# Gated cross-attention, causal attention and mixture of experts: one head's turning ahead of the next quad's scores on TensorE (two heads' in the last attention)

### What is the reference?

```python
scores = jnp.einsum('bqhd,bkhd->bhqk', q, k) * HEAD_DIM ** (-0.5)
scores = jnp.where(causal[None, None], scores, jnp.finfo(scores.dtype).min)
attn = jax.nn.softmax(scores, axis=-1)
ctx = jnp.einsum('bhqk,bkhd->bqhd', attn, v).reshape(B, S, N_HEADS * HEAD_DIM)
x = x + ctx @ wo
```

### What does the change do?

In each quad the turning of the first head is put ahead of the next quad's scores; in the last attention the turnings of the first two heads are. The other turnings stay behind the scores, each where it was. No instruction is added or removed, and no other engine's order changes.

```diff
                         keep_warm(1)
+                    first = 2 if s == B else 1
+                    if att:
+                        for a in range(first):
+                            turn(b, HG * q + a)
                     if att and q + 1 < NQ:
                         scores(b, q + 1)
                     if s == B:
                         keep_warm(2)
                     for a in range(HG):
-                        if att:
+                        if att and a >= first:
                             turn(b, HG * q + a)
```

### What does the profiler show before the change?

How to read it: one execution, slowest core, us unless ns; L and a number is a source line. 1 busy time by engine, 2 the same in 40 slices (tenths; PEclk the granted TensorE clock), 3 DMA queues, 4 the chain that set the end, 5 groups by cost and what they waited for, 6 DMA issues and landing times.

```text
span 1926.8 us, 26809 instructions
## 1 busy us (share of the span) xinstructions
PE 1553.0 (81%) x9216; PEld 1185.3 (62%) x9216; DVE 1179.3 (61%) x1730; ACT 887.9 (46%) x1973; POOL 809.6 (42%) x809
## 2 busy tenths in 40 slices
PE   5246877777967778777769787899999999999995
PEld 2234544555645555545547455778788899999973
DVE  4689658887578886589863343333332566656545
ACT  4443446664356663566641573121211466666510
POOL 0595135552256541366532121144321455655544
PEclk8555986888967898968888997999999999999997
DMA  5620001210101110001101112722120577777464
GB/s 196 234 77 22 23 6 33 61 45 28 40 22 50 50 39 29 11 28 55 45 23 66 56 40 80 314 83 93 50 71 1 197 251 252 250 249 261 153 236 158
DMA packets 92374, 191.56 MB, mean 99 GB/s; under 512 B 8704, under 2 KB 25600, under 8 KB 88912
## 3 DMA queue, kind: packets, MB, share of 16 engines
q1 hardware_dynamic: 87120, 173.07, 26.0%
q0 software_dynamic: 5120, 16.78, 2.6%
HBM read 136.21 MB, written 53.61 MB: 99 GB/s over the span
## 4 chain that ended last, share of the span: by engine, by line
PE 42%; DVE 5%; issue 5%; ACT 3%; POOL 3%; DMA 0%; DVEq 0%; ACTq 0%; SPq 0%; POOLq 0%
PE scores L528 21%; PE bank L528 12%; POOL yab L1947 2%; PE scores L647 1%; PE bank L675 1%; PE bank L592 1%; DVE YA L1396 1%; ACT EX L1051 1%; PE bank L839 1%; PE bank L660 1%; DVE HS L1386 1%; PE bank L702 1%; ACT PT L1059 1%; DVE nm L1438 1%; ACT bank L1016 1%
## 5 line engine op out<-in xcount | busy, mean ns | idle before, releaser
L1796 POOL TENSOR_TENSOR GB<-DU,BB 128x512 f32<-128x512 f32 x256 | 326.8, 1289 | 127.1 <-DVE HS L1386 68.1
L592 PE MATMUL bank<-ident,HS 128*128 128x128 f32 x896 | 185.3, 343 | 173.0 <-DVE YA L1396 118.6
L1386 DVE TENSOR_TENSOR_SCAN HS<-bank,GB 128x512 f32<-128x512 f32 x224 | 273.7, 1222 | 48.4 <-ACT bank L1016 23.9
L592 PEld LDWEIGHTS bank<-ident,HS 128*128 128x128 f32 x896 | 125.1, 172 | 222.7 <-DVE YA L1396 157.8
L1016 ACT ACTIVATE bank<-DL,aneg 128x512 f32<-128x512 f32 x224 | 154.9, 692 | 132.1 <-DVE HS L1386 130.8
L1396 DVE SCALAR_TENSOR_TENSOR YA<-bank,Ct,YA 128x512 f32<-128x512 f32 x224 | 165.0, 737 | 28.4 <-PE bank L592 26.3
L1059 ACT ACTIVATE PT<-bank 128x128 f32<-128x128 f32 (+3 forms) x256 | 110.8, 433 | 113.8 <-PE bank L660 112.5
L528 PE MATMUL scores<-xth,wgh 128*128 128x256 f32 x552 | 158.1, 286 | 2.1 <-DVE fa L1682 1.2
L528 PE MATMUL scores<-xth,wgl 128*128 128x256 f32 x552 | 156.1, 283 | 0.0
L528 PE MATMUL scores<-xtl,wgh 128*128 128x256 f32 x552 | 156.1, 283 | 0.0
L660 PE MATMUL bank<-ident,EX 128*128 128x128 f32 x640 | 129.5, 303 | 24.6 <-ACT PT L1059 23.3
(11 more groups left out here) (245 smaller groups left out, 3849.0 us busy)
## 6 DMA issues: line engine op xcount, KB each, us to landing
wgr<-wffn_in SPq DMA_DIRECT2D x108, 384.0 KB, 6.3
wdr<-wffn_in SPq DMA_DIRECT2D x81, 256.0 KB, 3.4
BB<-b_scratch SPq DMA_DIRECT2D x64, 256.0 KB, 3.2
xg<-V SPq DMA_DIRECT2D x1, 11776.0 KB, 38.8
xr<-xg SPq DMA_DIRECT2D x23, 512.0 KB, 5.7
yg<-ysb SPq DMA_DIRECT2D x23, 512.0 KB, 6.2
hah<-hhd SPq DMA_DIRECT2D x5, 1024.0 KB, 5.9
hal<-hhd SPq DMA_DIRECT2D x5, 1024.0 KB, 8.0
```

The lines of the kernel that those rows point to most:

```text
L592: mm = nc.tensor.transpose(state_bank(s, q)[:, et * P:(et + 1) * P], HS[:, n % 2, et, tt * P:(tt + 1) * P], ident[:])
L1386: nc.vector.tensor_tensor_scan(HS[:, n % 2, et, :], decay_bank(s, k), GB[:, k % 4, :], 0.0, ALU.mult, ALU.add).then_inc(scan_done, 1)
L1796: nc.gpsimd.tensor_tensor(GB[:, k % 4, :], DU[:, et, :], BB[:, n % 2, :], ALU.mult).then_inc(gb_ready, 1)
```

### How fast was the old version?

| | |
|---|---|
| median of 3 runs | 1927.52 us (1926.82 to 1930.18) |
| the profiled execution | 1928.64 us, its span 1926.8 us |
| busy: PE, DVE, ACT, POOL | 81%, 61%, 46%, 42% |
| mean granted clock of TensorE | 0.863 |
| first and last exponential of the attentions | 277.1 us, 1170.9 us |
| row maxima (64), 1 to 4 key blocks | 681 to 2292 ns |

### What happened to the run time?

The edit cost 0.57% of the run time.

The changed kernel takes 1940.02 us, median of 5 runs (1938.8 to 1944.28), against 1927.52 us; the ratio is 1.0057 with a 95% interval of 1.0044 to 1.0070, so it is slower by 8.5 to 13.5 us. The profiled execution spans 1938.2 us, 11.4 us more.

The account below looks back on a forecast made before the run. The prediction took each quad's cycle of weighing, scores, row maxima, exponentials and copies as the bound. Last attention 5 us, plus 10 and 1 beside the scan, gave +16 us, 1943.5 us; it predicted 1943 us, between 1926 and 1957.

Parts of the forecast that it names:

- No idle time to win at the scores: Between weighing and scores, TensorE waits for exponentials only three times, 19.9 us in all, at round starts; little to fill.
- The turning lies beside the cycle, and moved into it delays the maxima: First heads' turning runs during VectorE's maxima; moved ahead of scores, two turnings of 0.49 us delay three-block maxima about 1.0 us.
- Last attention, +5 us: Last attention, 16 quads: maxima about 1.0 us later with three blocks, less small gains and quads held by output product; +5 us.
- gains in the first quads: Last attention, quads with one key block: ScalarE's copies end later than the maxima, so a small gain was expected.
- Beside the scan, +11 us: Rounds with a scan: 21 quads where VectorE waited for scores lose 0.5 us each, 10 us; 27 others 0.05 each, 1 us.
- The way to the other side: Earlier first copy brings ScalarE's decay and exponentials earlier, some 0.2 us in each of 64 quads: 1915 us; faster by over 0.2%: 0.2.

### Why was the prediction right, and which of its terms were not?

**The outcome, and its cause.** The forecast was 1943 us, slower by 16, of which 5 in the last attention and 11 beside the scan; measured 1940.02 us, slower by 12.5 (8.5 to 13.5 by the interval of the ratio). In the traces, 4.1 us are lost in the rounds with a scan and 7.1 us in the last attention. Of the 7.1, only 1.6 are the new order itself; about 5.5 are TensorE's clock, which fell to half for 3.4 us four times where it had stayed full before. With filler matmuls in TensorE's gaps, the same changed order kept full clock and took 103.4 us there instead of 108.9 (101.8 before), and the whole kernel came from 1.0057 to 1.0022 of the time before. So the chief single cause of the measured slowdown in the traces is the clock, and the prediction had no clock in it. That its sum came near was luck: one term was too large, and an unseen one took its place.

**No idle time to win at the scores: right.** The prediction saw little for the change to fill: TensorE's wait for exponentials ahead of the scores was three times, 19.9 us in all, at round starts. The change took most of it away (2.6 us, three times), as the first turning now takes the same wait, and nothing came of that.

**The turning lies beside the cycle, and moved into it delays the maxima: right, with the wrong size.** The cycle is that of the prediction: weighing, next scores, row maxima, exponentials and copies. In a quad of three key blocks at full clock, weighing and scores started 1.38 us apart before (1120.79 to 1122.17) and 2.02 us apart after. Here is that place in the changed kernel's timeline:

```profile
1124.32 0.33 PE L671 MATMUL bank<-ident,rib 128*128 128x128 f32 x1 [0.77 <-ACT PT L1063]
...
1125.60 0.82 PE L660 MATMUL bank<-ident,EX 128*128 128x128 f32 x6
...
1126.34 0.93 PE L647 MATMUL scores<-QK 32*128 32x384 f32 x8
...
1127.64 1.76 DVE L1442 TENSOR_REDUCE nm<-scores 128x4 f32<-128x1536 f32 x1 [0.98 <-PE scores L650]
```

The prediction took two turnings of 0.49 us, 1.0 us. But 0.49 us is the record of three transposes from the start of the first to the end of the last; two turnings back to back have a record of 0.82 us, and push the scores away by only 0.64. The Trainium skill (TensorE: Matmul & The Clock Gate, sections Single matmul latency and Back-to-back issue gap) keeps the latency of one matmul apart from the distance between two; the trace agrees, 0.64 against 0.98.

**Last attention, +5 us: 7.1 measured, and mostly for another reason.** The order costs 1.6 us there at full clock and with filler in the gaps (103.39 against 101.82), with gains in the first quads as forecast: the four with one key block took 17.1 us against 18.0, the first eight 42.6 against 43.4. Of those 0.8 us about 0.2 are clock: the kernel with the change in the last attention alone, which had 6.8 us at half clock at the start like the kernel before (the changed kernel had 3.4), took 42.8. The other 5.5 us are the clock. What each half-clock stretch costs shows in the last attentions of all the kernels tried, first to last row maxima:

| half-clock stretches from the fifth quad on | old order | changed order |
|---|---|---|
| none | 101.8, 101.8, 101.9 | 103.4 |
| one | 103.9 | 105.6 |
| two | 105.1 | 106.7 |
| three | | 107.1 |
| four | 108.2 | 108.9 |

Each number is one kernel's trace, with or without filler. From none to four it is 1.4 to 1.6 us a stretch ((108.9 - 103.4) / 4 and (108.2 - 101.8) / 4). Of the 108.2, 105.1 and 103.9 us, 0.5 to 0.6 us lie ahead of the fifth quad; from there on the old order too has 1.4 us a stretch ((89.6 - 83.8) / 4). Across the table, the order is worth 0.7 to 1.7 us.

**Why the clock fell.** Every one of these stretches, in all kernels of the table, began from 0.2 us before to 1.4 us after TensorE took up work after a wait for ScalarE's copies before the weighing. The moved turnings made that gap longer. These are TensorE's weight loads for two of the weighings, the kernel before first and then the changed one:

```profile
1127.87 0.14 PEld L671 LDWEIGHTS bank<-ident,rib 128*128 128x128 f32 x1 [2.08 <-ACT PT L1059]
1162.53 0.14 PEld L671 LDWEIGHTS bank<-ident,rib 128*128 128x128 f32 x1 [2.72 <-ACT PT L1059]
1132.04 0.17 PEld L671 LDWEIGHTS bank<-ident,rib 128*128 128x128 f32 x1 [2.88 <-ACT PT L1063]
1172.31 0.14 PEld L671 LDWEIGHTS bank<-ident,rib 128*128 128x128 f32 x1 [3.73 <-ACT PT L1063]
```

2.08 us became 2.88 in the same quad, 2.72 became 3.73; as I read the order, TensorE has less left to do behind the scores and the copies come later. In the six kernels with filler, only two half-clock stretches began in the filled quads, both behind a gap of 2.97 us that had stayed open, and none behind the gaps left at 0.1 to 2.5 us. The Trainium skill (TensorE: Matmul & The Clock Gate, section What's actually happening) says that the clock is set by how busy the array has been of late, and the traces agree. But length isn't all. With the change beside the scan alone, the last attention's order and gaps were those of before (2.08, 1.66, 2.72 us at the same quads), and it lost full clock four times, 6.4 us; what differed was the moment at which it met those gaps. With no reordering at all, 0.7 us of extra work ahead of the last attention made it fall twice and the kernel 4.1 us slower. The same section of the Trainium skill says that what sets the clock runs freely and isn't reset when a kernel starts, and these runs agree. So the full clock of the kernel before at this place was not a property of its order alone.

**Beside the scan, +11 us: too large.** The step was "VectorE waited for scores in 21 quads, and there a turning of 0.5 us passes in full; 0.05 us in each of the other 27". Measured +4.1 us (791.5 against 787.5 us; 787.5, 787.6 and 787.7 in three other kernels with the old order there, and 788.2 in one with 0.7 us of work added at its end; 791.6 to 791.8 in three others with the new; one kernel of either order stood apart, 790.6 and 796.4). Cut at the starts of the row maxima, the 21 intervals that end with such a wait grew by 5.5 us in all, not by 10. First, less than 0.5 us passes in most of them. In batch 2, three key blocks, VectorE's rows are, the kernel before and then the changed one:

```profile
907.95 1.75 DVE L1438 TENSOR_REDUCE nm<-scores 128x4 f32<-128x1536 f32 x1
...
919.17 1.76 DVE L1438 TENSOR_REDUCE nm<-scores 128x4 f32<-128x1536 f32 x1 [1.15 <-PE scores L650]
```

```profile
913.10 1.75 DVE L1442 TENSOR_REDUCE nm<-scores 128x4 f32<-128x1536 f32 x1
...
922.91 0.27 DVE L1452 TENSOR_TENSOR cn<-bank,rbs 128x128 f32<-128x128 f32 x1
924.66 1.76 DVE L1442 TENSOR_REDUCE nm<-scores 128x4 f32<-128x1536 f32 x1 [1.49 <-PE scores L650]
```

The wait grew by 0.34 us (1.15 to 1.49), and so did the interval that it ends (11.22 to 11.56): the delay passed in full, but it is about half of the 0.64 that two turnings took back to back. Over the 21, nineteen intervals grew by 0.05 to 0.75 us, 7.2 in all or 0.4 each. Two shrank by 0.86 us each, and each of the two had 3.4 us less at half clock. Of the other intervals, six in which VectorE had been just in time (under 0.05 us of wait before, 0.27 to 0.89 after) grew by 3.0 us in all, where the prediction had 0.05 each. The nine that end at the eleventh, thirteenth and fifteenth maxima of each attention, with no wait in either kernel, changed by at most 0.03 us.

Second, the clock gave something back. The four quads with two key blocks took 42.7 us against 40.7 in batch 2, but were no slower in batches 0 and 1 (42.5 against 42.6, 42.7 against 43.0), because in the kernel before the first half of an output product had run at half clock there, as here:

```profile
590.42 0.63 PE L528 MATMUL bank<-wal,cth 128*128 128x512 f32 x1
590.85 0.63 PE L528 MATMUL bank<-wah,ctl 128*128 128x512 f32 x1
...
592.17 0.39 PE L528 MATMUL bank<-wah,cth 128*128 128x512 f32 x1
592.40 0.39 PE L528 MATMUL bank<-wal,cth 128*128 128x512 f32 x1
```

In the changed kernel all of it ran at 0.39 to 0.47 us a matmul, and that quad was 1.9 and 2.0 us shorter in the two batches. Over all the rounds with a scan the granted clock was no lower than before, the kernel before first:

```profile
276.35:1063.81 787.46, 603.23 (x3881) 414.78 (x3881) 594.73 (x783) 428.32 (x1037) 352.79 (x398) 0.81 0.12 39
277.45:1068.96 791.51, 605.35 (x3881) 416.62 (x3881) 595.84 (x782) 431.54 (x1037) 352.49 (x398) 0.82 0.13 38
```

So the 4.1 us there aren't lost to a lower clock; they are later scores, less what the clock gave back.

**The way to the other side: it did not come.** This was that an earlier first copy would let ScalarE's decays and exponentials come earlier, for 1915 us. The earlier turning did spare ScalarE waiting (79.8 to 45.3 us in the rounds with a scan), but the decays and exponentials it would have let go earlier wait for the scan (154.4 us ahead of the decays in the changed kernel) and the row maxima, not for the copies: ScalarE's wait for row maxima rose from 21.8 to 28.8 us.

**What stays open.** How much more than 4.1 us the later scores cost beside the scan, before the clock gave its part back, wasn't tried. With the gaps filled in both kernels, but not quite at their places, 9 us lay between them where the stretches alone explain 4.1 + 1.6 and a half-clock stretch of 1.5; the rounds with a scan also differ between traces of the same order there, by up to 5 us (787.5 to 790.6, 791.5 to 796.4). The filled kernel that kept full clock came to its last attention 1.6 us earlier than the changed one, so a part of what the filler saved may be owed to that moment; that the changed order takes 103.4 us at full clock holds either way. The 5.5 us are shown in single traces, and the ratios bear them out only in sum: 1.0057 without filler, 1.0022 with it. And whether the clock of the changed kernel fell for its longer gaps or for the moment at which they came isn't told apart: the old order lost it four times without longer gaps.

### What carries over to other kernels?

On an engine that works in order, moving off-path work ahead of the instruction that feeds the critical cycle costs its back-to-back time where the consumer already waits for it or is just in time, and nothing where the consumer has slack. Count the first kind by the idle time ahead of the consumer, take in those with a wait near nothing, and test one by the time from the consumer's start before it. Look at the granted clock of each stage before and after any reordering of TensorE: here the stage where gaps of 2.1 and 2.7 us grew to 2.9 and 3.7 lost 5.5 us through the clock and 1.6 through the new order itself. And where the clock is held up by filler over uneven gaps, a loss far from the change may be a matter of timing: compare with the gaps filled, in both kernels, before charging it to the order.

### What did the runs show of the hardware?

Half-clock stretches of 3.4 us (granted 0.50) came up twice in the last attention in an unchanged order of work after a shift of 0.7 us, and cost about 1.4 us each here. Four filler matmuls of bf16 128x512 (four in a row took 1.03 us) before each of eight weighings made the kernel before faster by 0.17% (0.08 to 0.26%), though their results are unused. And matmuls of 128x512 that start 0.43 us apart at half clock start 0.23 us apart at full clock (590.42 to 590.85; 592.17 to 592.40 in the same product).
